# A two-layer decoder block on one core: one combined factor for two normalisations in a row, and layer 0's x loaded ahead of its stage

## The chip, the core and the metric

The kernel runs on one core of a Trainium2 chip. The metric is the time of one execution on the device in microseconds (us), lower is better. The engines are TensorE (PE; its weight loads are listed as PEld), VectorE (DVE), ScalarE (ACT), GpSimd (POOL) and SyncE (SP), which here only starts transfers.

## The reference

x is (8, 256, 128): 2048 tokens of 128 features. Each sublayer normalises x and adds its result to x. Layer 0 has a causal-by-page attention, a causal and a cross attention side by side, and a mixture of 8 experts. Layer 1 has linear attention with its own feed-forward part, an attention block with two stages (a1, a2), and three tree-routed feed-forward parts whose results attend to each other. What matters here is that two sublayers of layer 1 begin with a normalisation of their own, which follows the block's normalisation directly:

```
def _layernorm(x, axis=-1, eps=1e-05):
    m = jnp.mean(x, axis=axis, keepdims=True)
    v = jnp.var(x, axis=axis, keepdims=True)
    return (x - m) / jnp.sqrt(v + eps)

# in the linear attention sublayer, applied to _layernorm(x)
def layer_norm(x, g, b):
    mu = jnp.mean(x, axis=-1, keepdims=True)
    var = jnp.var(x, axis=-1, keepdims=True)
    return (x - mu) * jax.lax.rsqrt(var + EPS_LN) * g + b
```

With v the variance of a token, the first normalisation gives c / sqrt(v + eps), where c is the centred token. That has mean 0 and variance v / (v + eps), so normalising it again gives c / sqrt((1 + eps) v + eps^2). Linear attention uses both: the doubly normalised value as its input, the singly normalised one (ya) as the base of its residual. The a1/a2 block uses only the doubly normalised one.

## The kernel before

Everything is kept with the 128 features on the partitions and tokens along the free dimension. A pass handles 1024 tokens, as two halves of 512, so each of the two layers runs twice. The order of stages is: setup; a loop of two passes over layer 0 (a hardware loop, Fori, whose body is one block of five instruction streams); the router and the experts; a loop of two passes over layer 1. Between blocks every engine meets at a barrier, and GpSimd clears the semaphores. The order of work within a block is written out by hand for each engine (`layer0_pe`, `layer1_act`, ...), and semaphores (Marks, Ring) tie the streams together.

One normalisation (`norm_pe`, `norm_act`, `norm_dve`) is a chain: TensorE multiplies by a centring matrix (line 358) into a bank of the ring rv; ScalarE squares it into sq (line 387); TensorE averages the squares over the features (line 369) into a bank of the ring ra; ScalarE takes Ln of it with eps as bias (line 395) and Exp with scale -0.5 (line 398), which gives the factor; VectorE multiplies the centred bank by it (line 412) and, where there are g and b, applies them (line 423). Each step is done for half 0 and half 1. In fp32 one product of 512 columns shows as two records.

Layer 1 calls this for l3 (into ya) and n1 (from ya into xn, with g and b), then runs linear attention: TensorE's kv products (line 1505), which ScalarE evicts in twelve activations (lines 1538, 1540, 1542), the product lq (line 447), evicted at lines 1546 and 1548, and VectorE's step at line 1562. Later it calls l4 (into ya) and ln1 (in place, with g and b), then a1x, the first normalisation of the a1 stage. The ring ra has four banks, claimed in order of the products; a claim waits until the bank's previous user has been read.

Layer 0's pass begins with SP loading x of this pass into xw in two halves (line 2096) and the context (line 2098), and with TensorE's centring of xw for l0. At its end, after the last residual, SP stores xw (line 2101), which the l2 normalisation also reads, and then the token rows (line 2105). SP waits at the end of the block for both stores. In setup, SP loads constants, vectors and layer 0's weights, the router's small matrix, and eight small pieces of a page mask (line 2014), which VectorE adds up at line 2059.

Of the kernel before, what the change touches and what calls it, by code (L numbers as in the profile page):

```python
# [27 lines left out]
P = 128  # L28
# [154 lines left out]
class Chip:  # L183


    def __init__(self, nc, ctx, marks):
# [3 lines left out]
        self.vec = sb("vec", [P, NVEC])  # L190
        self.ccol, n = columns(CONSTS)
# [215 lines left out]
def norm_dve(K, dve, name, dst, affine=None, second=None, rows=P):  # L407

    ring, rstd = norm_room(K, name)
    for s in range(HALVES):  # L410
        dve.wait_ge(*K.m.since("rstd", name, s))
        dve.tensor_tensor(dst[0:rows, half(s)], ring.bank(name, "c", s)[0:rows, :], rstd[0:rows, half(s)],  # L412
                          ALU.mult).then_inc(*ring.free((name, "c", s)))
        if second:
            other, g, b = second
            dve.wait_ge(*ring.freed(name, "c", s))
            dve.tensor_scalar(other[0:rows, half(s)], dst[0:rows, half(s)], K.V(g, rows=rows), K.V(b, rows=rows),
                              ALU.mult, ALU.add).then_inc(*K.m.done("affine", name, "second", s))
            dve.wait_ge(*K.m.since("affine", name, "second", s))
        if affine:  # L420
            g, b = affine
            dve.wait_ge(*ring.freed(name, "c", s))
            dve.tensor_scalar(dst[0:rows, half(s)], dst[0:rows, half(s)], K.V(g, rows=rows), K.V(b, rows=rows),  # L423
                              ALU.mult, ALU.add).then_inc(*K.m.done("affine", name, s))

# [699 lines left out]
def layer0_pe(K, pe):  # L1125
    norm_pe(K, pe, "l0", K.xw, lambda s: [K.m.since(f"x{s}_loaded")])
# [791 lines left out]
def layer1_pe(K, pe):  # L1918
    mixed_in_pe(K, pe)
    norm_pe(K, pe, "l3", K.xw, added(K, "moe"))  # L1920
    norm_pe(K, pe, "n1", K.ya, normed(K, "l3"))
# [5 lines left out]
    norm_pe(K, pe, "ln1", K.ya, normed(K, "l4"))  # L1927
    norm_pe(K, pe, "a1x", K.ya, affined(K, "ln1"))
    a1_and_a2_pe(K, pe)

    norm_pe(K, pe, "l5", K.xw, summed(K, "cross"))
    leaves_pe(K, pe)


def layer1_act(K, act):
    both_tables(act)
    norm_act(K, act, "l3")
    norm_act(K, act, "n1")
# [3 lines left out]
    norm_act(K, act, "l4")  # L1942
    norm_act(K, act, "ln1")
# [6 lines left out]
def layer1_dve(K, dve):  # L1950
    residual_dve(K, dve, "moe", K.xw, K.x_next)
    norm_dve(K, dve, "l3", K.ya)
    norm_dve(K, dve, "n1", K.xn, affine=("n1_g", "n1_b"))
# [5 lines left out]
    norm_dve(K, dve, "l4", K.ya)  # L1959
    norm_dve(K, dve, "ln1", K.ya, affine=("ln1_g", "ln1_b"))  # L1960
# [13 lines left out]
def build(nc, known, args):  # L1974
    (xT, ctxT, vec, const, early, moe, feed, late, wgT, leafsel, small, out) = args
    with ExitStack() as ctx:
# [24 lines left out]
        with nc.Block() as block:  # L2001
            @block.sync
            def _(sp):
                sp.dma_start(K.const[:, :], const).then_inc(*K.m.done("const_loaded", 0, n=16))
                for n, (dst, src) in enumerate((
                        (K.vec[:, :], vec), (K.early[:, 0:K.n0], early),
                        (K.wg[:, :], wgT))):
# [8 lines left out]
                sp.wait_ge(*K.m.since("weights", 2))  # L2016

            @block.vector
            def _(dve):
                dve.memset(K.sq[:, 0:2 * P], 0.0).then_inc(*K.m.done("page_room"))  # L2020
                dve.memset(K.zeros[:, :], 0.0).then_inc(*K.m.done("setup", "zeros"))
                dve.memset(K.shift[:, :, :], 0.0).then_inc(*K.m.done("setup", "shift"))
# [63 lines left out]
        with nc.Fori(0, PASSES) as i:  # L2086
            K.begin("first")
            with nc.Block() as block:
# [5 lines left out]
                def _(sp):  # L2094
                    for s in range(HALVES):
                        sp.dma_start(K.xw[:, half(s)], xT[:, bass.ds(i * PASS + s * HALF, HALF)]).then_inc(
                            *K.m.done(f"x{s}_loaded", n=16))
# [4 lines left out]
                        *K.m.done("x_stored", 0, n=16))  # L2102
                    for s in range(HALVES):
# [3 lines left out]
                    sp.wait_ge(*K.m.since("x_stored", 0))  # L2107
                    sp.wait_ge(*K.m.since("rows_stored", 1))

# [105 lines left out]
    "setup", "padding", "x_loaded", "x0_loaded", "x1_loaded",   # L2215
# [133 lines left out]
```

## Time and profile before

| | |
|---|---|
| median of 3 runs | 1652.31 us (1651.94 to 1652.32) |
| the profiled execution's own time | 1652.66 us |
| its span | 1651.1 us, 31375 instructions |
| busy: PE, DVE, ACT, POOL | 1388.7, 708.8, 679.1, 359.7 us |
| mean granted TensorE clock | 0.93 of 2.4 GHz |
| stages, from the span's start | setup to 13, layer 0 to 280 and to 549, router and experts to 690, layer 1 to 1169 and to the end |

The times in the rows are counted from the start of the span. The 1.56 us between the span and the execution's own time lie around it. Busy shares are means over stages with different limits. A wait is put down to what ended last by the profile. A row of the timeline can merge several instructions of one line (x4); its second number is then the time they took together. The letter q behind an engine's name marks its sequencer.

### The profile page before, as it was taken

How to read it: one execution, taken by the hardware profiler on the slowest of the kernel's cores; microseconds unless marked ns; L12 is line 12 of the kernel's file. 1: busy time of each engine (PE TensorE's matmuls, PEld its weight loads, DVE VectorE, ACT ScalarE, POOL GpSimd, SP SyncE). 2: the span in 40 equal slices, each digit the busy share in tenths (PEclk: the TensorE clock that was granted, in tenths of full speed). 3: DMA queues.
4: the chain of work that ended last, by engine and by line, in shares of the span. 5: the costliest groups of instructions: out<-in, count | busy, mean ns of one | idle time of the engine just before them, and what ended most of it. 6: DMA issues, size and time to landing. Idle time of an engine off the chain costs nothing. (4 is left out here: it accounts for less than half of the span.)

```text
span 1651.1 us, 31375 instructions
## 1 busy us (share of the span) xinstructions
PE 1388.7 (84%) x12987; PEld 739.9 (45%) x12987; DVE 708.8 (43%) x1746; ACT 679.1 (41%) x949; POOL 359.7 (22%) x425
## 2 busy tenths in 40 slices
PE   4897997787999489278889898899688889898998
PEld 1554543454654378143453353336432443443345
DVE  5637661645663611153742662201345723743102
ACT  1353453142445122145565664223325656563222
POOL 4409300705700071300460003000000640003000
PEclk9798998798999589689999999999889999899999
DMA  2000001000000721100000003000000000011000
GB/s 73 2 2 2 3 2 47 1 2 1 2 2 2 252 56 47 52 1 0 2 2 0 1 2 116 0 0 1 21 0 0 2 2 1 1 56 61 0 0 13
DMA packets 14754, 34.37 MB, mean 21 GB/s; under 512 B 2801, under 2 KB 9682, under 8 KB 14050
## 3 DMA queue, kind: packets, MB, share of 16 engines
q1 hardware_dynamic: 11154, 26.92, 4.7%
q0 software_dynamic: 3456, 5.37, 1.3%
q8 instruction: 110, 1.80, 0.5%
q14 instruction: 34, 0.28, 0.1%
HBM read 26.91 MB, written 5.36 MB: 20 GB/s over the span
## 5 line engine op out<-in xcount | busy, mean ns | idle before, releaser
L784 ACT ACTIVATE prob<-ps 128x1024 f32<-128x1024 f32 (+1 forms) x320 | 282.9, 936 | 317.6 <-PE ps L755 254.4
L690 DVE TENSOR_REDUCE negrows<-ps 128x2 f32<-128x512 f32 x384 | 244.8, 687 | 84.7 <-PE ps L916 47.4
L798 POOL TENSOR_TENSOR kept<-prob,const 128x256 f32<-128x256 f32 x128 | 89.2, 729 | 418.2 <-ACT prob L784 382.0
L837 PE MATMUL ps<-prob,const 128*32 128x256 f32 (+1 forms) x2560 | 159.8, 362 | 0.0
L626 POOL TENSOR_SCALAR rounded_qk<-ya,early 128x256 bf16<-128x256 f32 x64 | 61.6, 967 | 245.4 <-ACT ya L459 126.4
L837 PE MATMUL ps<-prob,v 128*32 128x256 f32 (+1 forms) x1792 | 113.2, 347 | 1.0 <-ACT prob L784 1.0
L837 PEld LDWEIGHTS ps<-prob,const 128*32 128x32 f32 x2560 | 77.2, 110 | 48.9 <-issue 14.1
L1738 PE MATMUL ps<-xn,early 128*128 128x512 f32 x192 | 93.1, 614 | 5.1 <-ACT q L1834 5.1
L387 ACT ACTIVATE sq<-ps 128x512 f32<-128x512 f32 x56 | 33.4, 597 | 150.6 <-PE ps L358 150.6
L671 PE MATMUL ps<-rounded_qk 32*128 32x256 bf16 (+1 forms) x768 | 73.1, 275 | 20.5 <-DVE negrows L684 12.0
L690 DVE TENSOR_REDUCE maxes<-ps 128x3 f32<-128x384 f32 x128 | 64.1, 552 | 36.8 <-PE ps L671 36.8
L447 PE MATMUL ps<-xn,late 128*128 128x512 f32 x136 | 65.9, 630 | 9.5 <-DVE xn L423 7.4
L938 PE MATMUL ps<-q,k 32*128 32x256 f32 x1024 | 70.2, 388 | 0.0
L412 DVE TENSOR_TENSOR xn<-ps,sq 128x512 f32<-128x512 f32 x40 | 27.6, 691 | 98.7 <-ACT sq L398 98.7
L916 PE MATMUL ps<-rounded_qk 32*128 32x256 bf16 x512 | 50.3, 277 | 20.3 <-DVE negrows L690 16.7
L1458 POOL COPY get_now<-get_at 128x16 uint32 (+1 forms) x3 | 0.6, 195 | 304.6 <-PE ps L837 272.9
L1834 ACT ACTIVATE q<-ps,vec 128x1024 f32<-128x1024 f32 x24 | 26.1, 1112 | 95.3 <-PE ps L1745 95.3
L755 PE MATMUL ps<-q,yb 32*128 32x256 f32 (+1 forms) x1024 | 63.1, 359 | 0.0
L837 PEld LDWEIGHTS ps<-prob,v 128*32 128x32 f32 x1792 | 43.9, 110 | 40.0 <-issue 25.7
L626 POOL TENSOR_SCALAR q<-ya,early 128x256 f32<-128x256 f32 x64 | 59.4, 934 | 0.0
L671 PEld LDWEIGHTS ps<-rounded_qk 32*128 32x128 bf16 x768 | 33.4, 98 | 55.3 <-issue 18.3
L1834 ACT ACTIVATE k<-ps,vec 128x1024 f32<-128x1024 f32 x24 | 26.7, 1114 | 73.8 <-PE ps L1745 73.8
(305 smaller groups left out, 2370.8 us busy)
## 6 DMA issues: line engine op xcount, KB each, us to landing
early<-in_feed SPq DMA_DIRECT2D x2, 3072.0 KB, 10.6
early<-in_moe SPq DMA_DIRECT2D x8, 512.0 KB, 11.5
late<-in_late SPq DMA_DIRECT2D x1, 3885.0 KB, 22.7
v<-x_kept SPq DMA_DIRECT2D x3, 512.0 KB, 8.0
early<-in_early SPq DMA_DIRECT2D x1, 1248.0 KB, 6.4
results<-xn SPq DMA_DIRECT2D x4, 270.0 KB
results<-xw SPq DMA_DIRECT2D x4, 270.0 KB
xw<-in_xT SPq DMA_DIRECT2D x4, 256.0 KB, 3.4
```

The lines of the kernel that those rows point to most:

```text
L447: pe.matmul(bank[0:outs, :], w, src[0:rows, half(s)], start=True, stop=True).then_inc(*K.ra.fill(name, g, s))
L626: pool.tensor_scalar(dst[:, g, seq(b)], part.query[:, seq(b)], K.bandcol[:, g:g + 1], None, ALU.mult).then_inc(*K.m.done("banded_" + form, ...
L671: mm = pe.matmul(bank[:, c0:c1], query, part.rough[row_block(j), b * SEQ:b * SEQ + keys], start=(n == 0 and kind != "page"), stop=(n == 1) ...
L690: op = dve.tensor_reduce(to, src, AX.X, ALU.max, negate=True)
L755: mm = pe.matmul(bank[:, kc * SEQ:(kc + 1) * SEQ - q0], part.key[row_block(j), b * SEQ + kc * P:b * SEQ + (kc + 1) * P], K.q[row_block(j), ...
L784: act.activation(K.prob[:, slot(n, i), :, 0:w], K.ra_pair(part.name, "t", b, h)[:, :, 0:w], ACT.Exp, scale=scale).then_inc(*K.ra.free((par ...
L798: pool.tensor_tensor(K.kept[:, i, a, :, :], src, K.C("upper").unsqueeze(1).broadcast_to((P, 2, P)), ALU.mult).then_inc(*K.m.done("kept", p ...
L837: mm = pe.matmul(bank[32 * j:32 * j + 32, at + q0:at + q1], ones if at else value, moving, start=(first and step == 0), stop=(last and ste ...
L916: mm = pe.matmul(bank[:, a * SEQ:(a + 1) * SEQ], query, K.kb[row_block(j), g, seq(b)], start=(a == 0), stop=(a == 1), skip_group_check=True)
L938: mm = pe.matmul(bank[:, kc * SEQ:(kc + 1) * SEQ], key, K.q[row_block(j), g, seq(b)], start=False, stop=(kc == 1), skip_group_check=True)
L1738: pe.matmul(bank, w1[:, r * PASS + m * P:r * PASS + (m + 1) * P], K.xn[:, half(s)], start=True, stop=False, skip_group_check=True)
L1834: act.activation(h.rearrange("p (s t) -> p s t", s=2), K.ra_pair("hid", r, m, 0), ACT.Relu, bias=K.V("f_b1", 8 * r + m)).then_inc(*K.ra.fr ...
```

## The change

Five edits:

- `twice_rstd_act` and `twice_norm_dve` take the place of two norm calls. From the variance bank of the first normalisation ScalarE computes Ln with scale 1 + eps and a bias of eps^2 (a new column, `eps_squared`, set in setup), then Exp: the combined factor. VectorE multiplies the centred bank by it and applies g and b.
- For l3 (`once`) ScalarE then computes the single factor as well, into the first quarter of k, and VectorE makes ya from it; the variance banks and the centred banks are released by these later steps.
- TensorE's products for n1 and ln1, and the squares, Ln, Exp and multiplies of these two normalisations, are gone.
- x of the first pass is loaded in setup, on SP's queue between the router's matrix and the page pieces; setup ends only when it has landed. TensorE's l0 no longer waits for x.
- Layer 0's pass no longer starts with a load of x. At its end, once l2 has been centred and the x store has landed, SP loads x of the other pass into xw (in the second pass this loads the first pass's x, which nothing uses). This stands in SP's queue ahead of the token rows, and the block ends only when it has landed.

```
--- before.py
+++ after.py
@@ -188,6 +188,7 @@
             return ctx.enter_context(nc.sbuf_tensor(name, shape, dt))
         self.m = marks
         self.vec = sb("vec", [P, NVEC])
+        self.eps_squared = sb("eps_squared", [P, 1])
         self.ccol, n = columns(CONSTS)
         self.const = sb("const", [P, n])
         self.bcol, n = columns([(x, P) for x in TO_BF16])
@@ -424,6 +425,49 @@
                               ALU.mult, ALU.add).then_inc(*K.m.done("affine", name, s))
 
 
+def twice_rstd_act(K, act, name, once):
+
+    for s in range(HALVES):
+        act.wait_ge(*K.ra.full(name, "v", s))
+        op = act.activation(K.sq[:, half(s)], K.ra.bank(name, "v", s), ACT.Ln, bias=K.eps_squared[:, :],
+                            scale=1.0 + EPS)
+        if once:
+            op.then_inc(*K.m.done("logs", name, s))
+            act.wait_ge(*K.m.since("logs", name, s))
+        else:
+            op.then_inc(*K.ra.free((name, "v", s)))
+            act.wait_ge(*K.ra.freed(name, "v", s))
+        act.activation(K.sq[:, half(s)], K.sq[:, half(s)], ACT.Exp, scale=-0.5).then_inc(
+            *K.m.done("rstd", name, "twice", s))
+    for s in range(HALVES) if once else ():
+        act.activation(K.k[:, 0, half(s)], K.ra.bank(name, "v", s), ACT.Ln, bias=K.V("eps")).then_inc(
+            *K.ra.free((name, "v", s)))
+        act.wait_ge(*K.ra.freed(name, "v", s))
+        act.activation(K.k[:, 0, half(s)], K.k[:, 0, half(s)], ACT.Exp, scale=-0.5).then_inc(
+            *K.m.done("rstd", name, s))
+
+
+def twice_norm_dve(K, dve, name, then, dst, g, b, once=None):
+
+    for s in range(HALVES):
+        dve.wait_ge(*K.m.since("rstd", name, "twice", s))
+        op = dve.tensor_tensor(dst[:, half(s)], K.rv.bank(name, "c", s), K.sq[:, half(s)], ALU.mult)
+        if once is None:
+            op.then_inc(*K.rv.free((name, "c", s)))
+            dve.wait_ge(*K.rv.freed(name, "c", s))
+        else:
+            op.then_inc(*K.m.done("affine", then, "plain", s))
+            dve.wait_ge(*K.m.since("affine", then, "plain", s))
+        dve.tensor_scalar(dst[:, half(s)], dst[:, half(s)], K.V(g), K.V(b), ALU.mult, ALU.add).then_inc(
+            *K.m.done("affine", then, s))
+    if once is None:
+        return
+    for s in range(HALVES):
+        dve.wait_ge(*K.m.since("rstd", name, s))
+        dve.tensor_tensor(once[:, half(s)], K.rv.bank(name, "c", s), K.k[:, 0, half(s)], ALU.mult).then_inc(
+            *K.rv.free((name, "c", s)))
+
+
 def normed(K, name):
     return lambda s: [K.rv.freed(name, "c", s)]
 
@@ -1123,7 +1167,7 @@
 
 
 def layer0_pe(K, pe):
-    norm_pe(K, pe, "l0", K.xw, lambda s: [K.m.since(f"x{s}_loaded")])
+    norm_pe(K, pe, "l0", K.xw, lambda s: [])
     project_pe(K, pe, "lat", [K.W0("w_down")], K.xn, normed(K, "l0"), outs=64)
     for s in range(HALVES):
         rope_pe(K, pe, "rq", K.W0("wq"), K.W0("wqs"), K.xn, normed(K, "l0"), P, [s])
@@ -1918,13 +1962,11 @@
 def layer1_pe(K, pe):
     mixed_in_pe(K, pe)
     norm_pe(K, pe, "l3", K.xw, added(K, "moe"))
-    norm_pe(K, pe, "n1", K.ya, normed(K, "l3"))
     linear_pe(K, pe)
     norm_pe(K, pe, "n2", K.ya, added(K, "proj"))
     ffn_pe(K, pe, "fc", K.W1("fc1"), K.W1("fc2"), K.xn, affined(K, "n2"))
 
     norm_pe(K, pe, "l4", K.xw, summed(K, "linear"))
-    norm_pe(K, pe, "ln1", K.ya, normed(K, "l4"))
     norm_pe(K, pe, "a1x", K.ya, affined(K, "ln1"))
     a1_and_a2_pe(K, pe)
 
@@ -1934,13 +1976,13 @@
 
 def layer1_act(K, act):
     both_tables(act)
-    norm_act(K, act, "l3")
-    norm_act(K, act, "n1")
+    squares_act(K, act, "l3")
+    twice_rstd_act(K, act, "l3", True)
     linear_act(K, act)
     norm_act(K, act, "n2")
     ffn_act(K, act, "fc", "fc1_b")
-    norm_act(K, act, "l4")
-    norm_act(K, act, "ln1")
+    squares_act(K, act, "l4")
+    twice_rstd_act(K, act, "l4", False)
     norm_act(K, act, "a1x")
     a1_and_a2_act(K, act)
     norm_act(K, act, "l5")
@@ -1949,15 +1991,13 @@
 
 def layer1_dve(K, dve):
     residual_dve(K, dve, "moe", K.xw, K.x_next)
-    norm_dve(K, dve, "l3", K.ya)
-    norm_dve(K, dve, "n1", K.xn, affine=("n1_g", "n1_b"))
+    twice_norm_dve(K, dve, "l3", "n1", K.xn, "n1_g", "n1_b", once=K.ya)
     linear_dve(K, dve)
     norm_dve(K, dve, "n2", K.xn, affine=("n2_g", "n2_b"))
     residual_dve(K, dve, "fc_down", K.ya, K.ya, K.V("fc2_b"))
     add_dve(K, dve, "linear", K.xw, K.ya, added(K, "fc_down"))
 
-    norm_dve(K, dve, "l4", K.ya)
-    norm_dve(K, dve, "ln1", K.ya, affine=("ln1_g", "ln1_b"))
+    twice_norm_dve(K, dve, "l4", "ln1", K.ya, "ln1_g", "ln1_b")
     norm_dve(K, dve, "a1x", K.xn, affine=("a1_lnx_g", "a1_lnx_b"), second=(K.yb, "a1_lny_g", "a1_lny_b"))
     a1_and_a2_dve(K, dve)
     add_dve(K, dve, "cross", K.xw, K.ya, summed(K, "a2out"))
@@ -2004,7 +2044,7 @@
                 sp.dma_start(K.const[:, :], const).then_inc(*K.m.done("const_loaded", 0, n=16))
                 for n, (dst, src) in enumerate((
                         (K.vec[:, :], vec), (K.early[:, 0:K.n0], early),
-                        (K.wg[:, :], wgT))):
+                        (K.wg[:, :], wgT), (K.xw[:, :], xT[:, 0:PASS]))):
                     sp.dma_start(dst, src).then_inc(*K.m.done("weights", n, n=16))
                 at = K.ccol["page"][0]
                 sp.wait_ge(*K.m.since("page_room"))
@@ -2013,12 +2053,13 @@
                         row = 32 * j + GROUPS + 4 * c
                         sp.dma_start(K.sq[row:row + 4, c * P:(c + 1) * P], const[0:P:32, at:at + P]).then_inc(
                             *K.m.done("page_loaded", 4 * c + j, n=16))
-                sp.wait_ge(*K.m.since("weights", 2))
+                sp.wait_ge(*K.m.since("weights", 3))
 
             @block.vector
             def _(dve):
                 dve.memset(K.sq[:, 0:2 * P], 0.0).then_inc(*K.m.done("page_room"))
                 dve.memset(K.zeros[:, :], 0.0).then_inc(*K.m.done("setup", "zeros"))
+                dve.memset(K.eps_squared[:, :], EPS * EPS).then_inc(*K.m.done("setup", "eps_squared"))
                 dve.memset(K.shift[:, :, :], 0.0).then_inc(*K.m.done("setup", "shift"))
                 dve.wait_ge(*K.m.since("const_loaded", 0))
                 for name in TO_BF16:
@@ -2092,20 +2133,21 @@
 
                 @block.sync
                 def _(sp):
-                    for s in range(HALVES):
-                        sp.dma_start(K.xw[:, half(s)], xT[:, bass.ds(i * PASS + s * HALF, HALF)]).then_inc(
-                            *K.m.done(f"x{s}_loaded", n=16))
                     sp.dma_start(K.ctx[:, :], ctxT[:, bass.ds(i * PASS, PASS)]).then_inc(
                         *K.m.done("ctx_loaded", 0, n=16))
                     sp.wait_ge(*K.ro.freed("wp_cross", 1))
                     sp.dma_start(x_kept[:, bass.ds(i * PASS, PASS)], K.xw[:, :]).then_inc(
                         *K.m.done("x_stored", 0, n=16))
+                    sp.wait_ge(*K.rv.full("l2", "c", 1))
+                    sp.wait_ge(*K.m.since("x_stored", 0))
+                    sp.dma_start(K.xw[:, :], xT[:, bass.ds(PASS - i * PASS, PASS)]).then_inc(
+                        *K.m.done("x_loaded", 0, n=16))
                     for s in range(HALVES):
                         sp.wait_ge(*K.rv.freed("by_token", s))
                         sp.dma_start(rows[:, bass.ds(i * TILES + 4 * s, 4), :], K.by_token[:, 4 * s:4 * s + 4, :]).then_inc(
                             *K.m.done("rows_stored", s, n=16))
-                    sp.wait_ge(*K.m.since("x_stored", 0))
                     sp.wait_ge(*K.m.since("rows_stored", 1))
+                    sp.wait_ge(*K.m.since("x_loaded", 0))
 
                 @block.scalar
                 def _(act):
...
```

## Rows read from the trace of the kernel before

**Rows 1.** The page's first part: busy time, share and instructions.

```profile
PE 1388.7 (84%) x12987; PEld 739.9 (45%) x12987; DVE 708.8 (43%) x1746; ACT 679.1 (41%) x949; POOL 359.7 (22%) x425
```

**Rows 2.** Waits: engine line waited for, total us, times, longest.

```profile
ACT sq L387 <- PE ps L358: 150.6, 52, 20.4
```

**Rows 3.** Timeline (start, us, engine, line; idle before), layer 1, l3 to lq.

```profile
695.90 1.98 PE L369 MATMUL ps<-sq,const 128*128 128x512 f32 x4
...
698.34 0.69 DVE L412 TENSOR_TENSOR ya<-ps,sq 128x512 f32<-128x512 f32 x1 [3.46 <-ACT sq L398]
698.92 0.63 ACT L398 ACTIVATE sq<-sq 128x512 f32<-128x512 f32 x1
...
703.79 0.69 DVE L412 TENSOR_TENSOR xn<-ps,sq 128x512 f32<-128x512 f32 x1 [3.52 <-ACT sq L398]
...
705.17 3.69 PE L1505 MATMUL ps<-late,xn 128*128 128x256 f32 x16 [1.84 <-issue]
...
706.31 0.38 ACT L1538 ACTIVATE q<-ps 128x256 f32<-128x256 f32 x1 [1.31 <-PE ps L1505]
...
710.61 1.02 ACT L1546 ACTIVATE yb<-ps 128x1024 f32<-128x1024 f32 x1 [0.78 <-PE ps L447]
...
712.58 1.29 DVE L1562 SCALAR_TENSOR_TENSOR yb<-yc,yb 128x512 f32<-128x512 f32 x2 [2.29 <-ACT yc L1548]
```

**Rows 4.** Timeline, layer 1, multiplies of l4 and ln1.

```profile
756.27 0.69 DVE L412 TENSOR_TENSOR ya<-ps,sq 128x512 f32<-128x512 f32 x1 [3.81 <-ACT sq L398]
...
761.72 0.69 DVE L412 TENSOR_TENSOR ya<-ps,sq 128x512 f32<-128x512 f32 x1 [3.52 <-ACT sq L398]
```

**Rows 5.** Timeline, end of setup and start of layer 0's first pass.

```profile
11.18 1.29 DVE L2059 TENSOR_TENSOR early<-groupsel,sq 128x512 bf16<-128x512 bf16 x2
...
13.15 1.28 ACT L380 ACT_TABLE_LOAD   x1 [13.15 <-PEq L2001]
...
16.73 3.78 PE L358 MATMUL ps<-xw,const 128*128 128x512 f32 x4 [4.93 <-DMA xw<-in_xT]
...
18.84 0.60 ACT L387 ACTIVATE sq<-ps 128x512 f32<-128x512 f32 x1 [4.41 <-PE ps L358]
```

**Rows 6.** Timeline, end of layer 0's first pass, start of its second.

```profile
269.28 0.37 SPq L2101 DMA_DIRECT2D x_kept<-xw  x1
...
275.41 1.17 SPq L2105 DMA_DIRECT2D rows<-k  x2
...
280.33 1.28 ACT L380 ACT_TABLE_LOAD   x1 [6.42 <-PEq L1993]
...
283.89 3.78 PE L358 MATMUL ps<-xw,const 128*128 128x512 f32 x4 [6.65 <-DMA xw<-in_xT]
```

**Rows 7.** Lines 2086, 2170, TensorE's loop branches: ns min/median/max, first and last start.

```profile
L2086 PEldq COMPARE_BRANCH  x2: 76/1776/3476, 280.2 to 549.6; - x2
...
L2170 PEldq COMPARE_BRANCH  x2: 79/2050/4022, 1165.8 to 1651.0; - x2
```

**Rows 8.** Windows in setup: busy by engine, clock, DMA share, GB/s.

```profile
6.00:6.50 0.50, 0.00 (x0) 0.00 (x0) 0.50 (x2) 0.00 (x0) 0.50 (x1) 1.00 0.99 419
...
9.00:9.50 0.50, 0.00 (x0) 0.00 (x0) 0.47 (x3) 0.00 (x0) 0.00 (x0) 1.00 0.02 1
```

**Rows 9.** Waits of SP's queue.

```profile
SPq L2108 <- DMA rows<-k: 4.1, 2, 2.1
```

**Rows 10.** The page's last part: transfers, KB each, median us to landing.

```profile
v<-x_kept SPq DMA_DIRECT2D x3, 512.0 KB, 8.0
...
xw<-in_xT SPq DMA_DIRECT2D x4, 256.0 KB, 3.4
...
x_kept<-xw SPq DMA_DIRECT2D x2, 512.0 KB, 2.6
```

**Rows 11.** Windows, layer 1 up to a1x's multiply, pass one and two.

```profile
690.00:769.00 79.00, 59.58 (x168) 29.21 (x168) 31.46 (x49) 36.08 (x57) 0.00 (x0) 0.91 0.01 4
1169.00:1254.00 85.00, 65.74 (x169) 32.57 (x170) 31.90 (x49) 35.49 (x57) 0.00 (x0) 0.84 0.00 1
```

More of the change, by code:

```diff
@@ L424, in norm_dve, with twice_rstd_act, twice_norm_dve @@
                               ALU.mult, ALU.add).then_inc(*K.m.done("affine", name, s))
+def twice_rstd_act(K, act, name, once):
+    for s in range(HALVES):
+        act.wait_ge(*K.ra.full(name, "v", s))
+        op = act.activation(K.sq[:, half(s)], K.ra.bank(name, "v", s), ACT.Ln, bias=K.eps_squared[:, :],
+                            scale=1.0 + EPS)
+        if once:
+            op.then_inc(*K.m.done("logs", name, s))
+            act.wait_ge(*K.m.since("logs", name, s))
+        else:
+            op.then_inc(*K.ra.free((name, "v", s)))
+            act.wait_ge(*K.ra.freed(name, "v", s))
+        act.activation(K.sq[:, half(s)], K.sq[:, half(s)], ACT.Exp, scale=-0.5).then_inc(
+            *K.m.done("rstd", name, "twice", s))
+    for s in range(HALVES) if once else ():
+        act.activation(K.k[:, 0, half(s)], K.ra.bank(name, "v", s), ACT.Ln, bias=K.V("eps")).then_inc(
+            *K.ra.free((name, "v", s)))
+        act.wait_ge(*K.ra.freed(name, "v", s))
+        act.activation(K.k[:, 0, half(s)], K.k[:, 0, half(s)], ACT.Exp, scale=-0.5).then_inc(
+            *K.m.done("rstd", name, s))
+def twice_norm_dve(K, dve, name, then, dst, g, b, once=None):
+    for s in range(HALVES):
+        dve.wait_ge(*K.m.since("rstd", name, "twice", s))
+        op = dve.tensor_tensor(dst[:, half(s)], K.rv.bank(name, "c", s), K.sq[:, half(s)], ALU.mult)
+        if once is None:
+            op.then_inc(*K.rv.free((name, "c", s)))
+            dve.wait_ge(*K.rv.freed(name, "c", s))
+        else:
+            op.then_inc(*K.m.done("affine", then, "plain", s))
+            dve.wait_ge(*K.m.since("affine", then, "plain", s))
+        dve.tensor_scalar(dst[:, half(s)], dst[:, half(s)], K.V(g), K.V(b), ALU.mult, ALU.add).then_inc(
+            *K.m.done("affine", then, s))
+    if once is None:
+        return
+    for s in range(HALVES):
+        dve.wait_ge(*K.m.since("rstd", name, s))
+        dve.tensor_tensor(once[:, half(s)], K.rv.bank(name, "c", s), K.k[:, 0, half(s)], ALU.mult).then_inc(
+            *K.rv.free((name, "c", s)))
 def normed(K, name):
@@ L2102, in _ @@
                         *K.m.done("x_stored", 0, n=16))
+                    sp.wait_ge(*K.rv.full("l2", "c", 1))
+                    sp.wait_ge(*K.m.since("x_stored", 0))
+                    sp.dma_start(K.xw[:, :], xT[:, bass.ds(PASS - i * PASS, PASS)]).then_inc(
+                        *K.m.done("x_loaded", 0, n=16))
                     for s in range(HALVES):
```

31 lines of the change are left out of this document (13 added, 18 removed).

## The prediction

> **What bounds the kernel now.** I began with the head of the page [rows 1]: TensorE is busy for 84% of the span, but no engine is full, so what counts is which wait ends last in each stretch. The list of waits [rows 2] shows ScalarE waiting 150.6 us for TensorE's centring product, always in a normalisation. The chain is: centre (TensorE), square (ScalarE), mean of squares (TensorE), Ln and Exp (ScalarE), multiply (VectorE). Each link waits for the one before, and two halves of 512 tokens fill the chain only in part. I then read the timeline where layer 1 normalises twice in a row [rows 3, 4], the start of layer 0's two passes [rows 5, 6], and, since two of those starts sit on a loop's way back, the branch instructions [rows 7]. The reader should see in [rows 6, 7] that a wait labelled as one for x has a second cause right under it.
>
> **Part 1, layer 1, the pair l4 and ln1.** From VectorE's multiply of l4 at 756.27 to that of ln1 at 761.72 is 5.45 us [rows 4]. Nothing of another stage runs in it. The new factor is got by one Ln and one Exp of the same shapes as before, from the variance of l4, so the multiply at 756.27 already yields what stood at 761.72, and the affine step and the next centring follow as they do now. Removed: 4 centring and 4 variance records on TensorE, 2 squares, 2 Ln, 2 Exp, 2 multiplies. No engine picks anything up. Gain 5.45 us in each of the two passes.
>
> **Part 2, layer 1, the pair l3 and n1.** The same distance, 698.34 to 703.79, is 5.45 us [rows 3], but here the single normalisation is still needed (ya, the base of the residual), and its factor is worked out behind the combined one: Ln, Exp, Ln, Exp on ScalarE, then two multiplies on VectorE, ahead of linear attention's work on both. TensorE's kv products would start at 705.17 - 5.45 = 699.72, and the first would be full 1.14 later, as in the rows (706.31 - 705.17), at 700.86. ScalarE ends the combined factor's last Exp at 698.92 + 0.63 = 699.55; the four extra instructions take, four like the 0.63 at 698.92, 2.5 in all, from 699.5 to about 702.0. So the first kv eviction waits 1.1 us. What is late next: ScalarE needs 709.83 - 706.31 = 3.52 us for the twelve evictions (it ended them 0.78 before 710.61) and ends them at 705.5. The product lq would be full at 710.61 - 5.45 = 705.16 on its own, so ScalarE takes it up at about 705.4 instead of 710.61: a shift of 5.2 to 5.3. VectorE's next chain, at 712.58, waits for that ScalarE work and shifts as much. The two multiplies for ya (0.69 each) fit on VectorE between 700.9 and 702.8, before its first kv work. The kv banks: with two claims fewer, the third and fourth kv products wait until the late Ln has read the variance banks, at 700.1 and 701.4; TensorE comes to them at 701.5 and 702.3. Hidden. Gain 5.25 us a pass, 0.2 lost. Were all of the extra ScalarE work on the path, the gain would be 5.45 - 2.5 = 2.95 (low end); 5.45 is the high end.
>
> Both pairs over two passes: 2 x (5.45 + 5.25) = 21.4 us.
>
> **Part 3, the first pass of layer 0.** Today x is asked for when the stage begins and TensorE starts at 16.73, while ScalarE's first instruction is at 13.15 [rows 5]. With x loaded in setup TensorE can start just after 13.15: 3.5 us gained. ScalarE's table load (1.28) ends at 14.43, before the first square could start (2.1 us after the first matmul, as 16.73 and 18.84 now). The load is not free in setup: it goes ahead of eight small page loads on SP's queue, which VectorE needs at 11.18 [rows 5]. Traffic stops today by about 9.5 [rows 8]; 512 KB at 419 GB/s add 1.25 us, and their landing moves to 11 or slightly later. I charge 0.1 (bounds 0 and 1). The memset of the new column falls while VectorE waits for the constants to land and costs nothing; if that cover were gone it would be some 0.1 us. Net 3.4.
>
> **Part 4, the second pass of layer 0.** Here the same 3.5 us seem to be on offer: ScalarE restarts at 280.33, TensorE at 283.89, "waiting for x" [rows 6]. But TensorE's way back through the loop [rows 7] is an instruction that takes 3476 ns when taken and 76 ns when not; taken at 280.2 it ends at 283.68. The second loop shows the same with no load of x in front: 4022 ns from 1165.8. So x lands only 0.2 us after TensorE could have started anyway, and that is all I count: 0.2 us. If the branch now took the other loop's 4.02, 0.35 would be lost. The Trainium skill, Runtime: NRT & Kernel Launch, section Instruction fetch mechanics, has it that a taken branch to a page outside the engine's small window stalls until the page is fetched. By that rule the second start gains next to nothing, and the trace agrees; without it the sum would be 3.3 larger (rival A).
>
> The new load at the end of the pass: it waits for the l2 centring and for the x store, which is issued at 269.28 [rows 6] and lands 2.6 later [rows 10], at 271.9. The nearest prices are 3.4 us for 256 KB and 8.0 for 512 KB behind a 3 MB transfer [rows 10]; the bus is otherwise idle, so I take 4.5: landed by 276.5, when the pass still waits for its rows until 278.7 (both row stores issued from 275.41 for 1.17 [rows 6], then a wait of 2.1 [rows 9]). SP is free again long before 275.41. At 8.0 it would land at 280.0 and cost 1.3 in the first pass and no more in the second, where the load is of no use (store and wait repeat there). I take 0. The context load leaves earlier; nobody waits for it there. The Trainium skill, DMA: Bandwidth & Descriptors, section Anatomy of one DMA, puts a transfer (on GpSimd's path) at about 2.0 us plus bytes over 436 GB/s, an estimate of 3.2 us for 512 KB; no run here shows this load yet, and the rows' 3.4 for half the bytes says it is rather more. Either way it stays hidden.
>
> **Sum.** 3.4 + 0.2 + 21.4 = 25.0 us off the profiled execution's 1652.66 (its span 1651.1 and 1.56 around it), which lies 0.35 above the median of the runs: 1652.3 - 25.0 = 1627.3 us.
>
> **The clock, in every case.** Layer 1's opening stages, the same work, take 79 us in pass one and 85 in pass two [rows 11]; the granted clock was 0.91 and 0.84 of full, that is, more of the 85 at 1.2 GHz. TensorE was idle for a quarter of both, in the waits of these chains. After the change every later stage comes at another moment, and which stages fall to the low level will be drawn anew. From the two rows this is worth up to 5 us either way for the pair of passes; I put it at 0 in the sum and at 5 in the range.
>
> **Rivals.**
> A. The branch is no bound; the second start gains like the first. For: the row at 283.89 names x. Against: [rows 7]. 1652.3 - 28.3 = 1624.0. Chance 0.08.
> B. The late factor for ya lies wholly on the path, or the kv banks wait for it: 2 x 2.3 less, 1631.9. For: it stands ahead of all of linear attention's ScalarE work. Against: that work then runs behind lq with 0.78 us of slack. Chance 0.12.
> C. The load at the end of a pass outlasts the rows' store, or slows it on the shared DMA engines: up to 2 x 1.3 less, 1629.9. For: it stands ahead of that store in SP's queue. Against: 2 us between its landing at 276.5 and 278.7. Chance 0.07.
> D. Slower than before, by the clock alone: a long stretch of 512-column products sinks to 1.2 GHz, where four records take 3.78 us [rows 6] and not 1.98 [rows 3], 0.45 more for each. It decides against the change from 25 / 0.45 = 56 more such records at the low level, a stretch of 50 us. Nothing in the attention or leaf stages gets less dense by the change. Chance 0.02.
> E. The change does not shorten the pairs because something else, not the chain, sets linear attention's start: only part 3 remains, 1648.7. Against it are rows that follow each other within 0.1 us. Chance 0.01.
> The forecast has 0.70.
>
> **Range.** 1627.3 less 5 of clock (A inside) is 1622.3; plus 5 (B and C inside) is 1632.3. Differences under 0.2% (3.3 us) can't be told from none. All cases but D and E are faster: 0.97, the same 0.01, slower 0.02.
>
> **What would show it.** l3's multiply directly followed by its affine step, and the kv products about 1.4 us after that multiply began, not 6.8; the first kv eviction about 1 us later than TensorE allows; VectorE's step after lq 5.2 us earlier against l3's multiply; the a1x centring 1.3 us after l4's multiply; TensorE's first matmul at 13.2; in the second pass still some 3.5 us between ScalarE's table load and the first matmul, with x long landed. The forecast is wrong if that gap closes, if the page loads push setup past 13.0, or if the clock's share of the opening stages moves by more than a few us.

## The result

| | median of its runs, us | ratio to the kernel before, 95% interval |
|---|---|---|
| the changed kernel | 1632.02 (1629.5 to 1635.22, 4 runs) | 0.9887 [0.9872, 0.9901] |
| the same, on another chip (e10 below) | 1631.06 (1629.65 to 1635.12, 4 runs) | 0.9873 [0.9853, 0.9892] |

It is 20 us faster where the forecast said 25.0. By its ratio, 0.9887 of 1652.3 is 1633.6 us, 1.3 above the upper end of the range; the median itself, 1632.02, lies 0.3 inside it. The profiled execution took 1635.22 us, the slowest of the four, with a span of 1633.6 against 1651.1, so the two traces differ by only 17.5. The trace of e10, the same kernel again, has a span of 1629.5 and is the one nearer to the median. I read both.

The head of the changed kernel's page answers to [rows 1]:

```profile
span 1633.6 us, 31279 instructions
PE 1381.9 (85%) x12955; PEld 738.3 (45%) x12955; DVE 706.1 (43%) x1743; ACT 668.3 (41%) x933; POOL 359.5 (22%) x425
```

**The two starts of layer 0.** The timeline of the changed kernel at its first start (to [rows 5]):

```profile
11.29 1.29 DVE L2100 TENSOR_TENSOR early<-groupsel,sq 128x512 bf16<-128x512 bf16 x2
...
13.26 1.28 ACT L381 ACT_TABLE_LOAD   x1 [13.26 <-PEq L2041]
...
13.36 3.75 PE L359 MATMUL ps<-xw,const 128*128 128x512 f32 x4 [1.56 <-PEq L2041]
```

The first product moved from 16.73 to 13.36 us: 3.37 gained, and the page pieces came 0.11 later, as put. The end of the first pass and the second start (to [rows 6]):

```profile
266.08 0.40 SPq L2139 DMA_DIRECT2D x_kept<-xw  x1
...
269.07 0.38 SPq L2143 DMA_DIRECT2D xw<-in_xT  x1
...
272.21 1.51 SPq L2147 DMA_DIRECT2D rows<-k  x2
...
277.37 1.28 ACT L381 ACT_TABLE_LOAD   x1 [6.66 <-PEq L2033]
...
280.67 3.78 PE L359 MATMUL ps<-xw,const 128*128 128x512 f32 x4 [6.62 <-issue]
```

TensorE's branch (to [rows 7]), the waits of SP's queue (to [rows 9]) and the load's time to landing (to [rows 10]):

```profile
L2127 PEldq COMPARE_BRANCH  x2: 76/1726/3376, 277.2 to 546.6; - x2
```

```profile
SPq L2142 <- DMA x_kept<-xw: 4.6, 2, 2.3
SPq L2129 <- DMA rows<-k: 3.9, 2, 2.0
```

```profile
xw<-in_xT SPq DMA_DIRECT2D x3, 512.0 KB, 3.8
```

x is asked for at 269.07 and lands 3.8 later, at about 272.9, long before the rows. ScalarE still restarts 3.3 us before TensorE, and the product at 280.67 no longer names x: its releaser is "issue". Under it lies the branch, 277.24 + 3.38 = 280.62. That the profile named a transfer in [rows 6] and the instruction stream was just behind it is what the forecast had read.

**Layer 1, l3 to lq** (timeline of e10, to [rows 3]; here TensorE ran at the full clock, as in the rows of before):

```profile
697.34 0.69 DVE L454 TENSOR_TENSOR xn<-ps,sq 128x512 f32<-128x512 f32 x1 [3.46 <-ACT sq L440]
...
698.76 3.69 PE L1549 MATMUL ps<-late,xn 128*128 128x256 f32 x16 [1.88 <-DVE xn L461]
...
700.39 0.63 ACT L446 ACTIVATE k<-k 128x512 f32<-128x512 f32 x1
700.93 0.37 ACT L1582 ACTIVATE q<-ps 128x256 f32<-128x256 f32 x1
701.06 0.69 DVE L467 TENSOR_TENSOR ya<-ps,k 128x512 f32<-128x512 f32 x1 [0.55 <-ACT k L446]
...
704.20 1.04 ACT L1590 ACTIVATE yb<-ps 128x1024 f32<-128x1024 f32 x1
...
706.19 1.29 DVE L1606 SCALAR_TENSOR_TENSOR yb<-yc,yb 128x512 f32<-128x512 f32 x2 [1.41 <-ACT yc L1592]
```

The kv products begin 1.42 after l3's multiply, not 6.83. The first is full 1.14 later, at 699.90, and its eviction starts at 700.93: 1.03 late, behind the late Exp, as worked out. lq's eviction comes 6.86 after l3's multiply, not 12.27: 5.41 gained where 5.2 to 5.3 was expected.

**Layer 1, l4 to a1's first keys.** Here is the surprise. The timeline of the changed kernel (to [rows 4], and further on):

```profile
749.49 0.69 DVE L454 TENSOR_TENSOR ya<-ps,sq 128x512 f32<-128x512 f32 x1 [3.81 <-ACT sq L440]
750.22 0.55 DVE L461 TENSOR_SCALAR ya<-ya,vec 128x512 f32<-128x512 f32 x1
...
750.82 3.26 PE L359 MATMUL ps<-ya,const 128*128 128x512 f32 x4 [1.89 <-DVE ya L461]
...
751.99 0.60 ACT L388 ACTIVATE sq<-ps 128x512 f32<-128x512 f32 x1 [1.29 <-PE ps L359]
...
757.16 0.69 DVE L413 TENSOR_TENSOR xn<-ps,sq 128x512 f32<-128x512 f32 x1 [5.15 <-ACT sq L399]
...
758.49 4.79 PE L491 MATMUL ps<-yb,late 128*128 128x512 f32 x6 [1.89 <-DVE yb L418]
...
762.42 1.02 ACT L503 ACTIVATE k<-ps 128x1024 f32<-128x1024 f32 x1 [4.06 <-PE ps L491]
```

The pair is shortened as planned: a1x's centring follows l4's multiply by 1.33. But from a1x's square to the first eviction of a1's keys, work that the change does not touch, it now takes 762.42 - 751.99 = 10.43 us. In the trace of before the same two instructions are 7.79 us apart:

```profile
764.21 0.60 ACT L387 ACTIVATE sq<-ps 128x512 f32<-128x512 f32 x1 [1.28 <-PE ps L358]
...
772.00 1.02 ACT L459 ACTIVATE k<-ps 128x1024 f32<-128x1024 f32 x1 [3.11 <-PE ps L447]
```

The windows of this stretch in pass one and two, before and then after (length, PE, PEld, DVE, ACT, POOL busy, granted clock, DMA share, GB/s), say why:

```profile
764.21:772.00 7.79, 5.29 (x11) 1.95 (x12) 3.49 (x7) 3.71 (x7) 0.00 (x0) 1.00 0.00 0
1247.95:1256.55 8.60, 6.07 (x11) 2.08 (x11) 3.47 (x6) 3.72 (x7) 0.00 (x0) 0.87 0.00 0
```

```profile
751.99:762.42 10.43, 8.34 (x11) 3.04 (x12) 3.49 (x7) 3.71 (x6) 0.00 (x0) 0.67 0.01 2
1226.95:1237.09 10.14, 8.25 (x11) 2.99 (x12) 3.47 (x6) 3.72 (x7) 0.00 (x0) 0.68 0.01 2
```

The same eleven products take 8.3 us where they took 5.3 and 6.1, because the granted clock is 0.67 of full where it was 1.00 and 0.87; VectorE's and ScalarE's busy time is the same. That is 2.64 + 1.54 = 4.2 us given back.

It is not the only place where the clock moved. Cut at the first centring of l3, at a1x's first square and at the first eviction of a1's keys, the whole span of four traces divides like this (e2, below, has the pairs without the move of x):

| stretch, us | before | changed | e10 | e2 |
|---|---|---|---|---|
| start to l3's centring | 693.99 | 690.90 | 692.99 | 696.78 |
| to a1x's square, pass one | 70.22 | 61.09 | 57.78 | 63.67 |
| a1x's square to the first key eviction | 7.79 | 10.43 | 10.40 | 7.80 |
| to l3's centring in pass two | 401.44 | 404.51 | 404.36 | 401.69 |
| to a1x's square, pass two | 74.51 | 60.01 | 60.07 | 61.30 |
| a1x's square to the first key eviction | 8.60 | 10.14 | 10.15 | 7.80 |
| to the end | 394.52 | 396.49 | 393.72 | 393.95 |

The two openings, where the pairs lie, are 23.6 us shorter in the changed kernel's trace and 26.9 in e10's, where the terms say 21.4. The two long rests of a pass, where no instruction was changed, are 5.0 and 2.1 longer. So the 4.2 us are one share of what the clock took and gave, the one that both traces of the changed kernel have alike. The windows of the changed kernel's opening stages up to a1x's multiply (to [rows 11]), which take in part of the low stretch, are 7.5 and 14.3 us shorter, and their mean clock is 0.88 and 0.86 against 0.91 and 0.84:

```profile
687.00:758.50 71.50, 54.51 (x153) 29.13 (x153) 30.06 (x47) 30.96 (x49) 0.00 (x0) 0.88 0.02 4
1162.80:1233.50 70.70, 54.34 (x153) 28.08 (x154) 30.35 (x47) 30.37 (x49) 0.00 (x0) 0.86 0.00 1
```

### The profile page after: what moved, and what is told of

It reads as the page before. It is cut to its first block and busy times, and to the rows that moved or that the text cites. A ratio compares the mean times of both kernels' runs of the same rounds, so it can differ in the third digit from the quotient of the medians.

```text
span 1633.6 us, 31279 instructions
## 1 busy us (share of the span) xinstructions
PE 1381.9 (85%) x12955; PEld 738.3 (45%) x12955; DVE 706.1 (43%) x1743; ACT 668.3 (41%) x933; POOL 359.5 (22%) x425
## 5 line engine op out<-in xcount | busy, mean ns | idle before, releaser
L388 ACT ACTIVATE sq<-ps 128x512 f32<-128x512 f32 x48 | 28.7, 597 | 140.2 <-PE ps L359 140.1
## 6 DMA issues: line engine op xcount, KB each, us to landing
early<-in_moe SPq DMA_DIRECT2D x8, 512.0 KB, 10.5
late<-in_late SPq DMA_DIRECT2D x1, 3885.0 KB, 21.4
```

## The experiments

Each kernel ran in five rounds beside the kernel before on the same chip; the ratio is to that. "Chain" is the time from a1x's square to the first eviction of a1's keys in the profiled run, pass one and two: 7.79 and 8.60 before, 10.4 and 10.1 in both traces of the changed kernel.

**e1 to e3: the parts alone, and the late factor.** e1 is the change without its new pairs, e2 without the move of x. e3:

```
     squares_act(K, act, "l3")
-    twice_rstd_act(K, act, "l3", True)
+    twice_rstd_act(K, act, "l3", False)
...
-        dve.wait_ge(*K.m.since("rstd", name, s))
-        dve.tensor_tensor(once[:, half(s)], K.rv.bank(name, "c", s), K.k[:, 0, half(s)], ALU.mult)
+        dve.tensor_tensor(once[:, half(s)], K.rv.bank(name, "c", s), K.sq[:, half(s)], ALU.mult)
```

> Only the move of x: all four normalisation pairs of layer 1 are as before. Clock theory (the terms of the sum are right, and layer 1's granted clock took back what is missing): layer 0's first start gains 3.4, the second 0.2, the later end of the row store costs 0.2, so 3.4 us faster than before, about 1648.7, and every instruction from the router on is earlier by about 3.1 in the trace. Transfer theory (rival C, the load of x disturbs the end of the pass or the setup): 2 us or less faster, 1650 or more.

> Only the pairs with one combined factor; x is loaded as before. Both parts of the change meet nowhere, so the two gains should add up to that of the whole change, 18.5 us by its ratio: with 3.4 from the move, about 15.1, 1637.0. Clock theory: the multiplies and affine steps of both pairs are earlier by 5.45 each against the step ahead of them in both passes, and the rest of the 21.4 is lost where the granted clock is lower than before. The forecast's sum without a clock term would give 1630.9.

> The changed kernel without the late factor: its two Ln and two Exp per pass are left out and ya is multiplied by the combined factor (so ya has another scale than the reference wants). The two multiplies for ya stay. Rival B (the late factor lies wholly on the path): 2 x 2.3 = 4.6 us faster than the changed kernel, 1628.5 or less. The forecast's step (0.2 a pass) and the clock theory: 0.4 us faster in work, with a scatter of up to 3 us either way by the clock; in the trace the first kv eviction starts as soon as its product is full, and the step after lq is about 0.2 us earlier against l3's multiply where the granted clock is the same.

e1: 1650.1 (12 runs), ratio 0.998 [0.9968, 0.9993], 3.3 us of 3.4, with an interval from 1.2 to 5.3; e2: 1635.05, 0.9896 [0.9876, 0.9917], 17.2 us of 21.4. So the move's term agrees with its run and the pairs fall short. e2's trace shows that the chain is not the whole reason: it is 18.1 us shorter than that of before, although both of its chains took 7.80. There the openings give 19.8, and 2.8 are lost ahead of layer 1, where e2 is the kernel before (table above).

e3 leaves out the late factor and multiplies ya by the combined one instead. It took 1633.0, 0.9883 [0.9859, 0.9906], no faster than the changed kernel. In the second pass of layer 1, lq's eviction came 15.42 us after the first product against 15.50 with the late factor; in the first, partly at the low clock in both traces, 16.33 against 16.28. So it costs 0.1 us a pass at most. Rival B is out.

**e4: keep TensorE busy in the gaps of the chains.**

```
+def filler_pe(K, pe, count):
+    for _ in range(count):
+        pe.matmul(K.ps[:, 2, :], K.B("ident"), K.bf[:, 0:HALF], start=True, stop=True)
...
     norm_pe(K, pe, "l4", K.xw, summed(K, "linear"))
+    filler_pe(K, pe, 6)
     norm_pe(K, pe, "a1x", K.ya, affined(K, "ln1"))
+    filler_pe(K, pe, 6)
```

and the same behind l3 and n2.

> The changed kernel with six extra bfloat16 products of 512 columns on TensorE behind each mean of squares of layer 1's l3, n2, l4 and a1x (into a bank that nobody reads): 1.3 us of work in a gap of 1.9 at the full clock, 2.6 at the low one. Clock theory (the idle gaps of these chains are what the low clock follows): fewer low stretches in layer 1's opening stages, granted clock there above 0.90 in both passes, and 3 to 7 us faster than the changed kernel, 1625 to 1629. If the gaps have no part in it: the same time, or up to 5 us slower where the extra products meet a low clock and delay the chain by 0.7 each (8 places).

1625.92 (1625.31 to 1627.08), 0.9839 [0.9819, 0.9858]: 6 us faster than the changed kernel, by work that computes nothing. The windows of the chain in its trace, and the extra products of pass one (timeline):

```profile
750.04:757.83 7.79, 6.58 (x17) 2.53 (x18) 3.50 (x7) 3.72 (x6) 0.00 (x0) 1.00 0.00 0
1221.31:1229.10 7.79, 6.58 (x17) 2.53 (x18) 3.49 (x7) 3.71 (x7) 0.00 (x0) 1.00 0.00 0
```

```profile
752.89 1.46 PE L1965 MATMUL ps<-bf 128*128 128x512 bf16 x6
...
754.85 1.12 PE L491 MATMUL ps<-yb,late 128*128 128x512 f32 x2 [0.50 <-DVE yb L418]
```

The clock is 1.00 in both passes and the chain is back at 7.79. The gap in front of the key projection was 1.89 us (row at 758.49 above) and is 0.50. The kernel is now 26.4 us faster than before, near the forecast's 25.0. The Trainium skill, TensorE: Matmul & The Clock Gate, section "A second HAM failure mode: psum-queue depth-cycling", tells of a kernel whose TensorE idles for moments between groups of products and whose clock goes back and forth between its levels for it. The changed kernel's trace agrees in part: from 752.2 to 755.5 us the granted clock is 0.50, from 755.7 to 758.9 it is 1.00, from 759.0 to 762.3 again 0.50, with gaps of 1.89 us. But chains with the same gap ahead of them also held the full clock (below).

**e5: the same filling in the kernel before** (behind l3, n1, n2, l4, ln1 and a1x).

> The kernel before with the same six extra products behind each mean of squares of layer 1's l3, n1, n2, l4, ln1 and a1x. It asks whether the low clock of the chains cost the change more than it cost the kernel before. Clock theory in its strong form (the change lost 4 to 5 us more to the clock there than the kernel before did): the kernel before gains at most 2 us by the extra products, 1650 or more, so that change and filling together are worth the 25 us that the sum of the forecast gave. Weak form (the chains cost both kernels alike): it gains as much as the changed kernel did, about 6 us, 1646, and the forecast's sum fell short for another reason.

1655.17 (12 runs), 1.0016 [1.0005, 1.0027]: slower by 2.7 us. The strong form holds. The kernel before had next to nothing to win at a1x: its chain was already 7.79 in one pass and 8.60 in the other. Where the 2.7 us went is not shown: in e5's trace the two openings and chains of layer 1 are together 1.7 us shorter than before, and the part ahead of layer 1, where nothing was added, is 2.9 longer.

**e8 and e9: each pair alone.**

> Only the pair l4 and ln1 with one factor, x and the pair l3 and n1 as before. The term was 2 x 5.45 = 10.9, which gives 1641.4. By the clock theory the shift at l4's affine step is the full 5.45 against l3's steps and part of it is given back where the a1x chain and the attention projections meet a low clock: 8 to 11 us faster than before.

> Only the pair l3 and n1 with the combined factor and the late one. The term was 2 x 5.25 = 10.5. Over the runs so far, a run's span and its granted clock go together, 0.88 us for each 0.001 of clock (fitted within each kernel). Read at one clock, 0.930, the two pairs together gave 20.2 us and l4 and ln1 alone 10.2. So theory 1 (the terms are right, the rest is clock): 10 us less than before at one clock, and whatever the clock makes of it in the median. Theory 2 (the late factor costs 2.3 a pass): 6 us at one clock.

e8: 1649.31 (12 runs), 0.9975 [0.9961, 0.9989]; only 3 to 4 us for a term of 10.9. Its chain is 10.34 and 10.12 us. Two of its twelve runs had a mean granted clock of 0.931 and 0.934 and took 1642.1, near the term's 1641.4; those at 0.920 to 0.923 took 1648.0 to 1651.6. e9: 1639.67, 0.9916 [0.9897, 0.9934], 13.3 us for a term of 10.5; its chain stays at 8.68 and 7.79. The expectation put all runs at one clock. Within a kernel a run is 0.9 us longer for each 0.001 that its mean granted clock is lower (an average over all of these runs). Put at 0.930 by that slope, an estimate, the move gives 2.7 us, l4 and ln1 10.5, l3 and n1 12, both pairs 20.3 and the whole change 24, for terms of 3.6, 10.9, 10.5, 21.4 and 25.0. So the terms were about right, and the rest goes with the clock.

**e10: the changed kernel again**, no edit; **e7: a pure delay** in front of layer 1:

```
                 mix_dve(K, dve)
+                for n in range(3):
+                    dve.memset(K.sq[:, :], 0.0).then_inc(*K.m.done("gate", "delay", n))
+                    dve.wait_ge(*K.m.since("gate", "delay", n))
```

> The changed kernel once more, unchanged, on this chip: how far its median is off the first measurement (0.9887) by itself. Theory 1: mean clock near 0.927 against 0.931 of the kernel before, and at one clock 23 to 25 us less than before; median 1630 to 1634. If the 1632.0 was an accident of four runs, the median is 1627 to 1629.

> The changed kernel with three memsets of 1024 columns on VectorE, one after the other, at the end of the router stage: some 3.2 us of pure delay ahead of layer 1 and nothing else. If the granted clock did not depend on when the stages come, the time would be 1632 + 3.2 = 1635.2. Clock theory: the low stretches of layer 1 fall on other stages, and the time of layer 1 by itself (from its first product to the end) differs from the changed kernel's 946 us by up to 5 us either way.

e10 confirms the first measurement. e7: 1634.99 (1631.7 to 1638.8), 0.989 [0.9872, 0.9908], 3 us slower than the changed kernel, the size of the delay itself: in the median the delay changed nothing else. In its trace, though, the first chain took 7.80 and the second 10.14, where the changed kernel has 10.4 and 10.1 with the same instructions, and single runs lie 7 us apart. So the moment at which the chain comes has a part in whether it meets the low clock.

**e13, e14, e15: where the filling works.** e13 has the extra products at l4 and a1x alone, e14 at l3 and n2 alone, e15 is e8 with all of them (n1 too).

> The changed kernel with the six extra products behind the means of squares of l4 and a1x alone (l3 and n2 left as they are). Theory: what the change lost stands where its two traces have low stretches that the kernel with all extra products does not have, at the a1x chain and the projection behind it in both passes. Then these two places give nearly all of the 6 us: 1626 to 1628. If it were the idle time in general, half: 1629.

> The changed kernel with the extra products behind the means of squares of l3 and n2 alone. By the theory that the loss stands at the a1x chain: 1630 to 1632, as without them. If it were the idle time in general: 1629. If any extra product helps by moving the later stages to other moments: 1626 to 1628, as the other one.

> Only the pair l4 and ln1 with one factor, and the extra products behind the means of squares of l3, n1, n2, l4 and a1x. Without them this pair alone gave 3 to 4 us of its 10.9 in the median, at a granted clock of 0.924 against 0.932 of the kernel before. Theory: the rest went to the low clock at the a1x chain and the projections behind it, so with the extra products the clock is back at 0.93 or above and the time is 1641 or less, 11 us under the kernel before. Otherwise, as before: 1646 to 1650.

e13: 1627.36, 0.9866 [0.9845, 0.9888], chain 7.79 and 7.79. e14: 1632.2, 0.9879 [0.9861, 0.9898], chain 10.38 and 10.13. Between these two medians, on one chip, lie 4.8 us for the same number of extra products, and the two chains account for 4.9: filling behind l4 and a1x pays, behind l3 and n2 it does not. (The ratios say 2 us, and their intervals overlap, as one of e13's five runs took 1635.7; the chains, 7.79 against 10.1 and more, do not overlap.) e15: 1644.65, 0.9954 [0.994, 0.9968]; the chain is mended (7.79 twice), and of the 6.8 us that e8 lacked by its ratio 3.5 are back by the ratios, 4.7 by the medians. 1641 was missed: the chain explains half to two thirds, and the rest stays open.

Over all profiled runs: with l4 and ln1 combined and no filling at a1x, 13 of 18 chains took over 10 us (the changed kernel, e2, e3, e6, e7, e8, e10, e12, e14). With l4 and ln1 as before and no filling, none of six did (before, e1, e9; 8.68 at most). With filling at a1x, ten of ten took 7.79 (e4, e5, e11, e13, e15).

The five of the 18 that held the full clock (both of e2, the first of e3, e6 and e7, 7.79 or 7.80) say what the gaps do not do. TensorE's rows and the windows of e2's chains:

```profile
759.28 2.37 PE L359 MATMUL ps<-ya,const 128*128 128x512 f32 x4 [1.89 <-DVE ya L461]
...
765.26 1.13 PE L491 MATMUL ps<-yb,late 128*128 128x512 f32 x2 [1.79 <-DVE yb L418]
```

```profile
760.45:768.25 7.80, 5.29 (x11) 1.95 (x12) 3.50 (x7) 3.72 (x7) 0.00 (x0) 1.00 0.01 2
1231.23:1239.03 7.80, 5.29 (x11) 1.95 (x12) 3.50 (x7) 3.72 (x7) 0.00 (x0) 1.00 0.01 2
```

The gap of 1.89 us in front of a1x's centring is there too, and the clock stays at 1.00. The gap in front of the key projection is 1.79, as before the change: its 1.89 in the changed kernel comes with the low clock.

**e6, e11, e12: the branch and the load at the end of the pass.** e6 writes both pass loops out:

```
-        with nc.Fori(0, PASSES) as i:
-            K.begin("first")
+        for i in range(PASSES):
+            K.begin(f"first{i}")
```

e11 is e6 with e4's filling. In e12 the load of x stands behind the rows' stores in SP's queue.

> The changed kernel with both pass loops written out, so that no branch is taken between passes. The forecast's step on the branch: TensorE starts layer 0's second pass some 3.3 us earlier and layer 1's up to 4 us earlier where nothing else ends later, so 3 to 6 us faster than the changed kernel, about 1627 to 1629. Rival A in another form (the way back costs nothing that another wait would not cost): the same time. If the code that now comes in sequence stalls in fetching elsewhere, it is seen as gaps that no wait explains.

> Both versions that beat the changed kernel in one: the pass loops written out, and the six extra products at l3, n2, l4 and a1x. If the two act on different things (the branches; the clock of the opening stages), their gains add: 1632 - 10 - 6 = 1616. If both only shifted the stages to luckier moments of the clock, there is nothing to add: 1620 to 1626.

> The changed kernel with the load of x at the end of layer 0's pass issued behind the two stores of the rows instead of ahead of them. The rows' store took 1.51 in place of 1.17 us and layer 0's second start was earlier by 2.96 where the first was by 3.4. If the load in front did that, the shift at the second start grows by 0.2 to 0.4; the load itself then lands later, by some 3.5 us after 272.4, and if it lands after TensorE's way back through the loop (276 to 277) the second start is late by that. By the median nothing that can be told: 1631 to 1634.

e6: 1621.71 (1619.52 to 1630.1), 0.9828 [0.9803, 0.9853], 10 us under the changed kernel. Its timeline at the second start of layer 0:

```profile
274.34 0.23 DVE L1249 COPY logits<-ps 128x64 f32<-128x64 f32 x1 [1.20 <-PE ps L1201]
...
276.80 1.28 ACT L381 ACT_TABLE_LOAD   x1 [5.83 <-PEq L2033]
...
276.84 3.75 PE L359 MATMUL ps<-xw,const 128*128 128x512 f32 x4 [2.54 <-PEq L2033]
```

TensorE starts with ScalarE and 2.3 us after VectorE's last work, where the changed kernel needed 6.2 (274.43 to 280.67): 4.0 saved. At layer 1's second start it is 3.6 (from VectorE's end to the first product, 3.6 in place of 7.1). So the branches cost 7.5 us. The rest of the 10 is not taken apart; one of its two chains was 7.80, which is 2.6 of clock. The Trainium skill, Runtime: NRT & Kernel Launch, section Instruction fetch mechanics, names such stalls as a reason to unroll. The runs agree. e11: 1616.77 (1616.52 to 1618.04), 0.9783 [0.9769, 0.9798]. The two gains add to within 1 us of 1616. It is the fastest version here, 15 us under the changed kernel.

e12: 1635.7, 0.9888 [0.9869, 0.9907]; its trace shows the price of the other order, in the waits of SP's queue:

```profile
SPq L2149 <- DMA xw<-in_xT: 6.6, 2, 3.3
```

The block now ends with x, 3.3 us of waiting a pass in place of 2.0, and ScalarE restarts 4.6 us after VectorE's last work and not 2.9. So ahead of the rows is the right place, though the times do not tell the two orders apart (0.9888 and 0.9887). What made the rows' store take 1.51 us (1.65 in e10, 1.17 in e6 with the same order) was not settled; it costs at most 0.3.

## Why the prediction was right, and where it failed

- **The first start, 3.4**: 3.37 in the trace, the 0.11 of the later page pieces included; 3.3 by e1's ratio. Right.
- **The second start, 0.2, bound by the branch**: the mechanism is right, and e6 shows the branch at its full price, 4.0 us. The 0.2 did not come: from VectorE's last work to the first product it is 6.2 us as before (6.26 before, 6.24 now), and the start is 3.22 earlier where the first was 3.37. Rival A is refuted: with x there since 272.9, TensorE still started at 280.67.
- **The load at the end of the pass, 0**: right; it landed in 3.8 us (I took 4.5) and nobody waited. The estimate of 3.2 from the Trainium skill, DMA: Bandwidth & Descriptors, section Anatomy of one DMA, was low by 0.6. Against the first start, the restart lost 0.2 to 0.4 (2.96 earlier at ScalarE against 3.37), by the slower store. Rival C's mechanism is real only in e12's order.
- **l3 and n1, 5.25 a pass**: 5.41 to lq's eviction where both traces ran at the full clock, with the 1.03 us delay of the first kv eviction where it was put. Rival B: e3, at most 0.1 us a pass and not 2.3.
- **l4 and ln1, 5.45 a pass**: a1x's centring moved up as said.
- **"The clock, in every case": 0 in the sum. This is the step that failed.** I reasoned that the low stretches would be drawn anew, as likely for as against. What the runs show in its place: with l4 and ln1 combined, a1x's chain and the key projection run at 0.67 of the full clock in 13 of 18 passes, at 10.0 to 10.4 us in place of 7.8 to 8.7, and in both traces of the changed kernel that is 4.2 us over its two passes. It weighs against the change and should have stood in the sum. The size was inside the 5 us that I allowed. That 25.0 less 4.2 is 20.8, between the two medians' 20.1 and 21.9 below the kernel before, is in part luck: other stretches moved by as much and cancelled (table above), and e2 lost its 3.3 us elsewhere. That the low clock makes the chain long, and not a wait, is shown by e4 and e13: with products put into its gaps the chain takes 7.79. Why the chain meets it now is not shown. TensorE is not less busy ahead of it: in the 10 us up to a1x's square it was busy for 6.62 us before and 6.63 after, at a clock of 1.00 both times. These windows, before and then after:

```profile
754.21:764.21 10.00, 6.62 (x14) 1.86 (x12) 3.81 (x6) 6.56 (x12) 0.00 (x0) 1.00 0.01 2
```

```profile
741.99:751.99 10.00, 6.63 (x14) 1.96 (x13) 4.38 (x7) 3.72 (x7) 0.00 (x0) 1.00 0.00 0
```

What differs is the order of bursts and gaps: before, the gaps in front of the centrings of l4, ln1 and a1x were 1.44, 1.40 and 1.79 us long, now those of l4 and a1x are 1.44 and 1.89 (row at 750.82). This order alone does not decide it, since e2 has it and kept the full clock. Two readings stand: that the new order leaves the chain open to the low clock, or that the change only moved it to moments at which the clock falls, which another shift can undo, as in e2 and e7's first pass. With six unfilled chains of the old order against 18, and one delay tried, the runs do not tell them apart.
- **Rival D** had the right kind (low clock, priced per product) at the wrong place: I looked for it in the long attention stages, not in the short chain right behind the edit.

Left open beside that: why e9 gained 2.8 more than its term, the rest of e8's loss, and why single runs of one kernel lie up to 10 us apart (1619.5 to 1630.1 in e6).

## What to carry to other kernels

When an edit changes a chain of short TensorE bursts between waits, price the burst that follows it at the low clock too, even if it was at the full one before: here that was 4.2 us against a sum of 25. If a chain meets the low clock in its gaps, a few cheap products into an unused bank can win it back: here 5 to 6 us. In the kernel before, whose chains mostly held the full clock, they won nothing. And a wait that the profile puts down to a transfer may have the next one, here the way back of a loop, right under it: read the sequencer's branch before you count on the gap.

## What the runs showed of the hardware

- A taken loop branch on TensorE stalls for 3.4 us (3376 ns; 76 ns when not taken), while ScalarE's, VectorE's, GpSimd's and SP's took 40 to 63 ns. Writing the loops out saved 4.0 and 3.6 us, and no stall took its place.
- In 13 of 18 profiled chains with gaps of 1.44 and 1.89 us in front of their groups of products the granted clock was at 1.2 GHz over part of the chain, and in five of 18, with the same gaps, at 2.4 throughout. With six bfloat16 products of 512 columns, 1.46 us in all, behind each mean of squares it stayed at 2.4 in ten of ten.
- The mean granted clock of a run and its time go together within one kernel: e8 took 1642.1 us at 0.931 and 0.934, and 1648.0 to 1651.6 at 0.920 to 0.923.
